# Two sets of transposed blocks in the second context attention of a Perceiver kernel

**Trace summary.** The page is one execution under the profiler, slowest core; times in us unless marked ns, Lnnn a source line. Parts: engine busy times, 40 slices in busy tenths (PEclk is TensorE's granted clock), DMA queues, the critical chain, the costliest instruction groups (busy, mean ns, idle before and its releaser), DMA issues. The chain is left out here.

```text
span 2587.8 us, 61939 instructions
## 1 busy us (share of the span) xinstructions
PE 2330.1 (90%) x23416; PEld 1876.8 (73%) x23416; DVE 1800.1 (70%) x4001; ACT 1288.3 (50%) x2509; POOL 728.7 (28%) x907
## 2 busy tenths in 40 slices
PE   8999999999999999967779898989676669999986
PEld 7888888888888888857667776777442258888873
DVE  7888887878888887866876666667552367666615
ACT  5555555545555555526555554555211264555553
POOL 1434224433234342230054554453000010010000
PEclk9999999999999999978889999999677689999996
DMA  7666666666666666538457777776387563444310
GB/s 261 222 237 235 237 224 233 228 243 232 239 238 221 241 234 224 201 138 294 153 198 254 261 261 256 270 257 244 125 337 287 222 203 99 132 130 130 91 47 23
DMA packets 179172, 540.98 MB, mean 209 GB/s; under 512 B 18012, under 2 KB 113456, under 8 KB 172736
## 3 DMA queue, kind: packets, MB, share of 16 engines
q1 hardware_dynamic: 176352, 528.52, 57.6%
q0 software_dynamic: 2304, 8.39, 1.0%
q10 hardware_dynamic: 224, 0.10, 0.0%
HBM read 356.76 MB, written 180.19 MB: 207 GB/s over the span
## 5 line engine op out<-in xcount | busy, mean ns | idle before, releaser
L522 PE MATMUL l0x_psum<-l0x_fast 128*128 128x512 f32 x1764 | 435.7, 399 | 1.6 <-DVE l0x_fast L728 1.0
L522 PEld LDWEIGHTS l0x_psum<-l0x_fast 128*128 128x128 f32 x1764 | 322.3, 188 | 90.3 <-issue 22.1
L640 ACT ACTIVATE l0x_sbuf<-l0x_sbuf 128x896 f32<-128x896 f32 x224 | 251.5, 1126 | 234.9 <-DVE l0x_sbuf L751 234.9
L1839 DVE CUSTOM_DVE_ANT_0 l3x_sbuf<-l3x_psum,key_bias,l3x_sbuf 128x896 f32<-128x896 f32 x224 | 249.2, 1150 | 92.7 <-PE l3x_psum L1683 76.9
L1769 ACT ACTIVATE l3x_sbuf<-l3x_psum 128x512 f32<-128x512 f32 x392 | 221.4, 599 | 179.1 <-PE l3x_psum L1701 172.5
L502 PE MATMUL l0x_psum<-l0x_fast 128*128 128x448 f32 x1344 | 300.1, 372 | 0.0
L751 DVE CUSTOM_DVE_ANT_0 l0x_sbuf<-l0x_psum,l0x_sbuf 128x896 f32<-128x896 f32 x224 | 249.1, 1150 | 21.8 <-PE l0x_psum L537 21.8
L502 PEld LDWEIGHTS l0x_psum<-l0x_fast 128*128 128x128 f32 x1344 | 244.2, 188 | 26.0 <-DVE l0x_fast L734 0.3
L771 DVE STREAM_TRANSPOSE l0x_sbuf<-l0x_sbuf 128x896 f32<-128x896 f32 x224 | 245.9, 1108 | 3.3 <-DMA turns<-l0x_sbuf 2.3
L734 DVE TENSOR_TENSOR l0x_fast<-l0x_psum,l0x_fast 128x448 fp32r<-128x448 f32 x224 | 137.9, 623 | 119.3 <-ACT l0x_fast L613 118.4
L1699 PE MATMUL l3x_psum<-l3x_fast,key_bias 128*128 128x256 f32 x784 | 207.6, 296 | 0.7 <-DVE l3x_fast L1849 0.7
(11 more groups left out here) (778 smaller groups left out, 4209.0 us busy)
## 6 DMA issues: line engine op xcount, KB each, us to landing
turns<-l0x_sbuf SPq DMA_DIRECT2D x112, 896.0 KB, 4.1
l0x_sbuf<-turns SPq DMA_DIRECT2D x112, 896.0 KB, 4.9
turns<-l1x_sbuf SPq DMA_DIRECT2D x56, 896.0 KB, 6.2
l1x_sbuf<-turns SPq DMA_DIRECT2D x56, 896.0 KB, 4.8
last_keys<-ctx_high SPq DMA_DIRECT2D x112, 224.0 KB, 3.4
ahead<-in_L_ffn_W SPq DMA_DIRECT2D x18, 1024.0 KB, 11.4
experts<-in_L_ffn_W SPq DMA_DIRECT2D x18, 1024.0 KB, 12.6
l0x_sbuf<-in_ctxT SPq DMA_DIRECT2D x14, 896.0 KB, 6.9
```

Source lines behind the costliest of these rows:

```text
L522: mm = pe.matmul(ps[:, :], x[:, c, t * T:(t + 1) * T], weights[w][:, c, :], start=(j == 0), stop=(j == len(products) - 1))
L640: act.activation(out, src, ACT.Exp, scale=-1.0, bias=self.negm[:, n % 2, 2 * pr + a:2 * pr + a + 1], accum_out=self.rs[:, m % self.RING, a ...
L1839: dve.tensor_tensor_reduce(junk[:, a, :].rearrange("p (i c) -> p i c", i=2), ps_s[a][:, :, 0:HALF], bias[:, n * CH:(n + 1) * CH].bitcast(F ...
```

**Old kernel.**

| what | value |
|---|---|
| median of 3 runs | 2588.95 us (2587.29 to 2595.37) |
| profiled execution | 2589.47 us, span 2587.8 us |
| second context attention | about 1314 to 1855 us of the span |
| there, 1330 to 1850 us: TensorE, DVE, ScalarE busy | 472.0, 346.7, 274.3 us of 520 |
| there, share of the 16 DMA engines | 0.60 to 0.74 |
| write of `blocks` to `turns`, 896 KB | 6.2 us from issue to landing (median) |
| read of `turns` into `pT`, 896 KB | 4.8 us from issue to landing (median) |

**Reference program.**

```python
xn = layernorm(x, ln_x_g, ln_x_b)            # context, 12544 x 256
ln = layernorm(latents, ln_l_g, ln_l_b)      # state, 128 x 256
q = ln @ Wq
kv = jnp.concatenate([xn, ln], axis=1) @ Wkv
k, v = jnp.split(kv, 2, axis=-1)
...
sim = jnp.einsum('bhid,bhjd->bhij', q * scale, k) * scale
sim = jnp.where(full_mask[:, None, None, :], sim, max_neg)
attn = jax.nn.softmax(sim.astype(jnp.float32), axis=-1).astype(sim.dtype)
out = jnp.einsum('bhij,bhjd->bhid', attn, v)
out = out.transpose(0, 2, 1, 3).reshape(b, m, INNER) @ Wo
return layernorm(out, ln_o_g, ln_o_b)
```

**Change tried.** The second attention, which has no `side`, gets two sets of `blocks`, used in turn; the first keeps one. DVE's transpose of step m then waits for the write of step m - 2. The order of the work on every engine stays.

```diff
@@ __init__
         self.p = s.sb("p", [128, 2, CH])
-        pair = s.sb("pair", [128, 4 * CH])
+        self.SETS = 1 if side is not None else 2
+        pair = s.sb("pair", [128, (2 + 2 * self.SETS) * CH])
         self.e = pair[:, 0:2 * CH].rearrange("p (a k) -> p a k", a=2)
-        self.blocks = pair[:, 2 * CH:4 * CH].rearrange("p (g t c) -> p g t c", g=4, c=32)
+        self.blocks = pair[:, 2 * CH:(2 + 2 * self.SETS) * CH].rearrange("p (j g t c) -> p j g t c", j=self.SETS, g=4, c=32)
@@ sp_scatter
-        sp.dma_start(self.A["turns"][j], self.blocks.rearrange("p g t c -> p (g t c)")).then_inc(s.sem(f"blocks_out{j}"), 16)
+        sp.dma_start(self.A["turns"][j],
+                     self.blocks[:, m % self.SETS, :, :, :].rearrange("p g t c -> p (g t c)")).then_inc(s.sem(f"blocks_out{j}"), 16)
@@ dve_blocks
-        s, j = self.s, m % 2
+        s, last = self.s, m - self.SETS
         dve.wait_ge(s.sem(f"p{a}"), m + 1)
-        self.wait(dve, f"blocks_out{1 - j}", (m + 1) // 2 * 16)
-        dve.transpose(self.blocks[:, :, a * CT:(a + 1) * CT, :].rearrange("p (u h) t c -> p t h u c", h=2),
+        if last >= 0:
+            dve.wait_ge(s.sem(f"blocks_out{last % 2}"), (last // 2 + 1) * 16)
+        dve.transpose(self.blocks[:, m % self.SETS, :, a * CT:(a + 1) * CT, :].rearrange("p (u h) t c -> p t h u c", h=2),
                       self.e[:, a, :].rearrange("p (t h r u) -> p t h u r", t=CT, h=2, u=2)).then_inc(s.sem("blocks"), 1)
```

**Predicted.** The prediction took SyncE's chain of transfers to bound the second attention: from 2589 us, about 55 steps times 0 us and perhaps 3 us at late writes and the edges gave 2586 us, range 2564 to 2596.

**After the run.** Change in run time: +0.64%.

The kernel with two sets took 2604.29 us (median of 9 runs, 2594.95 to 2615.21) against 2588.95 us of the kernel before on the same chip (9 runs): ratio 1.0064, 95% interval 1.0048 to 1.008. It is slower by some 15 to 17 us; the forecast was 2586, with a range up to 2596. The profiled execution has a span of 2604.5 us, 16.7 us more than before.

A forecast was written before the change was run, and what follows sets the result against it.

The forecast's parts named there:

- DVE's wait for the write vanishes: Second attention, before DVE's transposes: the 69.8 us wait for the write goes, but few or none of it comes off the time.
- SyncE's chain: Second attention: SyncE's one chain of transfers, not DVE's wait, was doubted to leave TensorE's 34.2 us wait for reads removable.
- The write's landing stays where it is: Second attention: a write issued 1 us after the read instead of 2.2 lands equally, so the next read goes no sooner.
- 55 steps times 0 us: Second attention: gain of 0 us in each of about 55 steps, with perhaps 3 us at late writes and edges.
- The rival: Second attention: early write shares DMA engines; read lands about 0.5 us later in half of 55 steps; 2603 us, slower 0.12.

**Why the prediction was wrong.**

The main cause of the outcome is the early issue of the write of the blocks, 1.0 instead of 2.2 us after the read before it, with a load issued between them. With two sets the kernel took 2604.3 us; with the same two sets, the same early transposes, and nothing but SyncE held for 0.8 us before each write, it took 2589.8 us, as much as the kernel before (ratio 1.001, 0.9994 to 1.0027).

- *DVE's wait for the write vanishes, and it is not on the path.* Right. It went from 69.8 to 0.5 us, and the time did not fall. What is more, the wait was a symptom: with one set, and the write merely issued ahead of the load, it was 1.7 us.
- *SyncE's chain (read, load, write, wait for the write, read) sets the pace.* Right. With the write put ahead of the load in that chain the time fell to 2547.7 us with two sets and to 2552.7 us with one, and TensorE's wait for the reads fell from 34.2 to 7.3 and 10.2 us.
- *The write's landing stays where it is, however early the write is issued.* This is the step that failed. It was drawn from two steps, with writes issued 2.2 and 3.2 us after the read, which let the next read go after 8.33 and 8.27 us. The two held different loads, one of the mean and one of the scale, and over the stage, before the change, scale steps took 9.08 us on average and mean steps 8.40; so it was in part luck that they came out level. Among the scale steps alone the six with the write at 2.2 us took 9.3 us on average, the five with it at 3.2 to 4.3 us 8.8. The forecast carried the level on to 1.0 us, outside what the rows held. There the next read went after 9.1 us with a mask or a mean load and 9.8 with a scale load. The term of "55 steps times 0 us" measured 0.6 to 0.8 us on average in the 32 steps with a 448 KB load, of the 44 from the fifth read to the forty-ninth, and nothing in the other 12: 21.7 us on these 44 steps of the profiled execution. Over all 55 steps the chain grew from 506.7 to 526.0 us, by 19.3 us; it began 3.0 us sooner in that execution, and the rest, 16.3 us, is nearly all of the 16.7 us that the span grew.
- *The rival: the early write shares the engines with the read, which lands 0.5 us later; 2603 us.* The time was this one, and the kind of cause too, sharing in place of queueing. Its object was another: the read landed 0.2 us later, the small load 0.6 to 1.0 us later, and the write itself 0.6 to 0.8 us later, counted from the read. The next read waits for the write, so it went later. The price came close in part by luck: it was 0.5 us in half of 55 steps, and 0.6 to 0.8 us was measured in 32. This way was given 0.12.

The loads show that the queue is not served strictly one after the other: a load issued ahead of the write landed 5.7 to 5.9 us after its issue when the write came 2.2 us after the read, and 6.4 to 6.8 us when it came 1.0 us after. The Trainium skill, on its page "DMA: Bandwidth & Descriptors", section "Two DMAs through the same engine are not ordered", says that the descriptors of a queue start in order but are pipelined, and that an engine's read and write sides are separate queues. On the pipelining this trace agrees, by the 0.6 to 1.0 us that a later issue added to an earlier one; whether the two sides are apart no run here shows.

Sharing at an unchanged rate would delay the load and leave the end of the group where it was. That the write too lands later means that the group as a whole moved more slowly, and the DMA packets show where: in the 32 steps a packet of the load took 198 ns on average against 159 before the change, one of the read 95 against 90, one of the write 273 against 274. With SyncE held for 0.8 us before each write they took 163, 91 and 274 ns. With two sets and the load issued behind the write, the write's packets took 325 ns and the load's 164. Each time the packets that took longer were those of the transfer issued ahead. Why they did is open. It is not that the small loads spread one row over 128 partitions: with plain loads for mean and scale, of the same size, the early write still cost 14.0 us (2605.9 against 2591.8 us with SyncE held for 0.8 us before it). Steps with a plain 896 KB load lost nothing, though its packets went from 180 to 192 ns, and no run explains that. Whether the reading and writing of HBM at once is to blame was not tried.

**What to carry to other kernels.**

Where a chain of transfers sets the pace, free the chain and not the engine that waits for it: here the order of two issues was worth 1.5%, and a second buffer, which took away 69.8 us of waiting, cost 0.64%. What a second buffer releases is an earlier transfer, so ask which transfers it will run among before counting the wait as won. A level seen in two rows is weak when they differ in something else, as here in the load; beyond their edge it is a guess and should have its own term and its own chance.

**What the runs showed of the hardware.**

Issuing a transfer sooner can make it land later. Here a write of 896 KB behind a load of 448 KB, issued 1.2 us sooner after the read before it, landed 0.6 to 0.8 us later after that read, and the load landed later too (5.7 to 5.9 us became 6.4 to 6.8). Behind a load of 896 KB it did not (11.09 and 11.05 us from read to read). It was the load's packets that took longer, 198 ns against 159, and not the write's. A wait that is already met cost SyncE 30 ns (27 of them 0.81 us, 45 of them 1.36 us), which makes a fine delay for tests like these.
